# A spectral recurrence on GpSimd: 72 lanes instead of four, and its output product on VectorE

## The diff under test

Each of the 72 segments gets a partition of its own, so that the recurrence's operations have 4 or 2 elements per lane instead of 72 or 36. The layouts are changed by writing to DRAM and reading back: nine transfers on GpSimd's queue, with a wait behind eight of them. The clamps move to VectorE. The second division takes its inverse with a power on GpSimd; the last reciprocal stays on VectorE and is asked for before the second image of expert 6. TensorE turns the features (two columns each) into token rows ahead of the last expert's first output, and VectorE forms the spectral term by twelve scalar_tensor_tensor operations with a weight that is scaled early.

```diff
-        outw_rows = sb("outw_rows", [B, 2, B, C])
+        outw_rows = sb("outw_rows", [128, 2, C])
-        sE = place("sE", CHAINS, CL + 2, 2, 2, CN)
-        sprod = place("sprod", CHAINS, 2, 2, CN)
+        sa_seg = place("sa_seg", SEGS, CL)
+        sE = place("sE", SEGS, CL + 2, 2, 2)
+        sprod = place("sprod", SEGS, 2, 2)
...
+            def moved(dst, src, n):
+
+                pool.dma_start(dst, src).then_inc(s("spec_moved"), 16)
+                pool.wait_ge(s("spec_moved"), 16 * n)
+
             pool.wait_ge(s("sa_ready"), 1)
-
-            link(g.tensor_scalar(sa[:, 0:N], sa[:, 0:N], 3.0, -3.0, ALU.min, ALU.max))
-            link(g.tensor_scalar(sa[:, 0:N], sa[:, 0:N], -2.0, 0.0, ALU.add, ALU.add))
-            av = sa.rearrange("p (n l) -> p l n", l=CL)
-            shape = [CHAINS, 2, 2, CN]
+            moved(spec_a.rearrange("(p t) -> p t", p=CHAINS), sa, 1)
+            moved(sa_seg, spec_a.rearrange("(q l) -> q l", l=CL), 2)
+            shape = [SEGS, 2, 2]
             for i in range(CL):
                 new, p1, p2 = sE[:, i + 2], sE[:, i + 1], sE[:, i]
-                link(g.tensor_tensor(sprod, p1, wide(av[:, i, :].unsqueeze(1).unsqueeze(1), shape), ALU.mult))
+                link(g.tensor_tensor(sprod, p1, wide(sa_seg[:, i:i + 1].unsqueeze(2), shape), ALU.mult))
                 link(g.tensor_tensor(sprod, sprod, p2, ALU.subtract))
                 step(g.tensor_tensor(new[:, :, 0], sprod[:, :, 0], p1[:, :, 1], ALU.add))
                 link(g.tensor_tensor(new[:, :, 1], sprod[:, :, 1], p1[:, :, 0], ALU.subtract))
...
+            moved(spec_map.rearrange("(q m) -> q m", m=16), smap_seg.rearrange("q r o w i -> q (r o w i)"), 3)
+            moved(smap.rearrange("p n r o w i -> p (n r o w i)"), spec_map.rearrange("(p m) -> p m", p=CHAINS), 4)
             for n in range(CN - 1):
...
+            moved(spec_y.rearrange("(p m) -> p m", p=CHAINS), sy.rearrange("p n w i -> p (n w i)"), 5)
+            moved(sy_seg.rearrange("q w i -> q (w i)"), spec_y.rearrange("(q m) -> q m", m=4), 6)
...
-                if power is None:
-                    g.tensor_tensor(t[0], t[0], t[1], ALU.add).then_inc(s("spec_square"), 1)
-                else:
-                    link(g.tensor_tensor(t[0], t[0], t[1], ALU.add))
-                    step(g.tensor_tensor(t[4], t[0], power, ALU.pow))
+                link(g.tensor_tensor(t[0], t[0], t[1], ALU.add))
+                step(g.tensor_tensor(t[4], t[0], power, ALU.pow))
...
-            pool.dma_start(se, sd[B:CHAINS]).then_inc(s("backward_moved"), 16)
-            pool.wait_ge(s("backward_moved"), 16)
-
-            link(g.tensor_tensor(gf, sd[0:B, :, 0:N], se[:, :, 0:N][:, :, ::-1], ALU.add))
+            moved(spec_d.rearrange("z (q l) -> q z l", l=CL), sd_seg, 7)
+            both = spec_d.rearrange("z (p t) -> p z t", p=CHAINS)
+            pool.dma_start(sd, both[0:B]).then_inc(s("spec_moved"), 16)
+            moved(se, both[B:CHAINS], 9)
+
+            link(g.tensor_tensor(gf, sd[:, :, 0:N], se[:, :, 0:N][:, :, ::-1], ALU.add))
...
-            pool.wait_ge(s("spec_inverse"), 2)
+            pool.wait_ge(s("spec_inverse"), 1)
...
-                    if moe == 1 and isinstance(e, int) and (e, b) == (EXPERTS - 2, 0):
+                    if moe == 1 and isinstance(e, int) and (e, b) == (EXPERTS - 2, 1):
 
                         dve.wait_ge(s("spec_square"), 1)
-                        v.reciprocal(spec_inverses, spec_squares).then_inc(s("spec_inverse"), 1)
+                        v.reciprocal(gt[:, 0], gt[:, 2]).then_inc(s("spec_inverse"), 1)
                     parts(e, par, b)
-                    if moe == 1 and isinstance(e, int) and (e, b) == (LAST, 0):
-                        dve.wait_ge(s("spec_square"), 2)
-                        v.reciprocal(gt[:, 0], gt[:, 2]).then_inc(s("spec_inverse"), 1)
...
             expert(EXPERTS - 2, 0)
-            expert(LAST, 1)
+            hidden(pe, moe, LAST, 1, 0)
+            outputs(LAST - 1, 0, 1)
+            hidden(pe, moe, LAST, 1, 1)
             if moe == 1:
 
                 pe.wait_ge(s("feats_ready"), 1)
-                pe.wait_ge(s("moe_gelu"), 2 * EXPERTS * HC + 2 * EXPERTS * HC)
-                for i in range(NT):
-                    r = ROWS[i % 3]
+                pe.wait_ge(s("moe_gelu"), (2 * LAST + 1) * HC + 3 + 2 * EXPERTS * HC)
+                for j in range(3):
                     for z in range(2):
-                        last = mm(P[0:r, i // 2, i % 2 * C:(i % 2 + 1) * C], gf[:, z, (i % 3) * 128:(i % 3) * 128 + r],
-                                  outw_rows[:, z, i // 3, :], start=(z == 0), stop=(z == 1))
-                    last.then_inc(s("spec_o"), 1)
+                        last = mm(P[0:ROWS[j], 0, 4 * j + 2 * z:4 * j + 2 * z + 2], gf[:, z, j * 128:j * 128 + ROWS[j]], ident[0:B, 0:B],
+                                  start=True, stop=True)
+                last.then_inc(s("feats_turned"), 1)
+            outputs(LAST, 1, 0)
             outputs(LAST, 1, 1, (0, 1, 2))
             turn_y(0)
             outputs(LAST, 1, 1, (3, 4, 5))
...
-            v.tensor_scalar(sa[:, 0:N], P[0:CHAINS, 6, 0:N], rows[0:CHAINS, 6, 0:1], None, ALU.add).then_inc(s("sa_ready"), 1)
+            link(v.tensor_scalar(sa[:, 0:N], P[0:CHAINS, 6, 0:N], rows[0:CHAINS, 6, 0:1], 3.0, ALU.add, ALU.min))
+            v.tensor_scalar(sa[:, 0:N], sa[:, 0:N], -3.0, -2.0, ALU.max, ALU.add).then_inc(s("sa_ready"), 1)
...
+                link(v.tensor_tensor(outw_rows[:, :, :], outw_rows[:, :, :], rows[:, 5, :].unsqueeze(1).broadcast_to([128, 2, C]), ALU.mult))
 
             def spectral_in():
 
-                for i in range(NT):
-                    r = ROWS[i % 3]
-                    dve.wait_ge(s("spec_o"), i // 2 * 2 + 2)
-                    step(v.tensor_tensor(yn[0:r, i, 0:C], P[0:r, i // 2, i % 2 * C:(i % 2 + 1) * C], rows[0:r, 5, :], ALU.mult))
-                settle()
-                for i in range(NT):
-                    r = ROWS[i % 3]
-                    step(v.tensor_tensor(yn[0:r, i, 0:C], yn[0:r, i, 0:C], x2[0:r, i, :], ALU.add))
-                settle()
+                dve.wait_ge(s("feats_turned"), 1)
+                step(v.tensor_copy(gf_col[:, 0:2].rearrange("p j z b -> p (j z b)"), P[:, 0, 0:8]))
+                link(v.tensor_copy(gf_col[0:TXT, 2].rearrange("p z b -> p (z b)"), P[0:TXT, 0, 8:12]))
+                for z in range(2):
+                    for i in range(NT):
+                        r = ROWS[i % 3]
+                        x_ = yn[0:r, i, 0:C] if z else x2[0:r, i, :]
+                        step(v.scalar_tensor_tensor(yn[0:r, i, 0:C], outw_rows[0:r, z, :], gf_col[0:r, i % 3, z, i // 3:i // 3 + 1], x_,
+                                                    ALU.mult, ALU.add))
+                    settle()
+
                 y_out(dve, 1, 0, (1,))
                 finish(0)
                 y_out(dve, 1, 1, (1,))
```

More of the change, by code:

```diff
@@ L51 @@
 CHAINS = 2 * B
+SEGS = CHAINS * CN
 PATCH_CUTS = (0, 2, 6, 11, KP)
@@ L256, in fusion_kernel @@
         sa = place("sa", CHAINS, SL, col=shared)
-        sE = place("sE", CHAINS, CL + 2, 2, 2, CN)
-        sprod = place("sprod", CHAINS, 2, 2, CN)
+        sa_seg = place("sa_seg", SEGS, CL)
+        sE = place("sE", SEGS, CL + 2, 2, 2)
+        sprod = place("sprod", SEGS, 2, 2)
+        snorm = place("snorm", SEGS, 8)
+        smap_seg = place("smap_seg", SEGS, 2, 2, 2, 2)
         smap = place("smap", CHAINS, CN, 2, 2, 2, 2)
@@ L261, in fusion_kernel @@
         ssum = place("ssum", CHAINS, 24)
[L262 to L266, removed]
+        sy_seg = place("sy_seg", SEGS, 2, 2)
+        su = place("su", SEGS, 2)
+        sp_ = place("sp_", SEGS, CL + 1, 2)
+        st = [place(f"st{k}", SEGS, CL + 1, 2) for k in range(2)]
+        sdiv = place("sdiv", SEGS, 5, CL)
+        sd_seg = place("sd_seg", SEGS, 2, CL)
+        sd = place("sd", B, 2, SL)
         se = place("se", B, 2, SL)
@@ L269, in fusion_kernel @@
         gt = place("gt", B, 3, N)
-        spec_squares, spec_inverses = st[0][:, 0:CL, 0], sE[:, 0:CL, 0, 0]
-        powers = place("powers", CHAINS, 2, CN)
+        powers = place("powers", SEGS, 2, CL)
+        gf_col = place("gf_col", 128, 3, 2, B)
+        spec_a = nc.dram_tensor("spec_a", [CHAINS * SL], F32).ap()
+        spec_map = nc.dram_tensor("spec_map", [SEGS * 16], F32).ap()
+        spec_y = nc.dram_tensor("spec_y", [SEGS * 4], F32).ap()
+        spec_d = nc.dram_tensor("spec_d", [2, CHAINS * SL], F32).ap()
         assert cursor[0] <= ARENA - NT * C
@@ L432, in spectral @@
                 link(g.memset(ap, value))
-            link(g.memset(sE[:, 0, 0, 0, :], 1.0))
-            link(g.memset(sE[:, 1, 1, 0, :], 1.0))
+            link(g.memset(sE[:, 0, 0, 0:1], 1.0))
+            link(g.memset(sE[:, 1, 1, 0:1], 1.0))
             link(g.memset(sy[:, 0, 1, 0:1], 1.0))
+            def moved(dst, src, n):
+                pool.dma_start(dst, src).then_inc(s("spec_moved"), 16)
```

(59 more changed lines are left out.)

## The computation

```python
def bk_green_diag(a):                       # a: [2, 333], complex
    def step(c, ai):
        d = ai - 1.0 / c
        return (d, d)
    d0 = aT[0]
    _, d_rest = jax.lax.scan(step, d0, aT[1:])                 # forward
    eN = aT[-1]
    _, e_rest = jax.lax.scan(step, eN, aT[:-1], reverse=True)  # backward
    ...
    G = 1.0 / (d + e - aT)
v = jnp.clip(x @ v_w + v_b, -3.0, 3.0)
a = (-2.0 + v).astype(jnp.complex64) - 1j
G = bk_green_diag(a)
feats = clip(stack([G.real, G.imag], -1), -10.0, 10.0)
h = gelu(einsum('bnd,edf->bnef', x, w1) + b1)                  # 8 experts
y = einsum('bnef,efd->bned', h, w2) + b2
ffn_out = einsum('bne,bned->bnd', comb, y)
return ffn_out + bk_scale * (feats @ out_w + out_b)
```

## Where the time went without the edit

| | us |
|---|---|
| median time (range) | 690.27 (686.49 to 695.29) |
| the profiled execution: its time, its span | 689.32, 687.5 |
| busy over the span: TensorE, VectorE, ScalarE, GpSimd | 603.9, 442.3, 361.0, 215.1 |
| mean granted clock of TensorE | 0.907 |
| first instruction of the recurrence, last one of the features | 519.8, 667.6 |
| its 19 steps (four operations each), busy | 47.3 |
| its scan over segments (17 x 3 operations), busy | 24.7 |
| first and second complex division, start to end | 609.5 to 618.9, 628.0 to 646.4 |
| copy se<-sd: last operation ahead ends, first one behind starts | 646.4, 648.7 |
| VectorE starts scaling expert 6, second image | 644.3 |
| TensorE busy in 520 to 630 us | 109.2 of 110.0 |
| granted clock in 650 to 668, 668 to 676, 676 to 687.5 | 1.00, 0.54, 0.80 |
| products of the last expert output, second image | 674.7 to 682.4 |
| one VectorE operation of 128 x 192 on the spectral term | 0.35 |

### Its profile

How to read it: one execution, slowest core, us unless ns; L and a number is a source line. 1 busy time by engine, 2 the same in 40 slices (tenths; PEclk the granted TensorE clock), 3 DMA queues, 4 the chain that set the end, 5 groups by cost and what they waited for, 6 DMA issues and landing times.

```text
span 687.5 us, 9785 instructions
## 1 busy us (share of the span) xinstructions
PE 603.9 (88%) x3420; PEld 533.6 (78%) x3420; DVE 442.3 (64%) x886; ACT 361.0 (53%) x660; POOL 215.1 (31%) x257
## 2 busy tenths in 40 slices
PE   5897887798779888799999999985599999999897
PEld 5766575467567778688999999953477899999886
DVE  0574744446666674547866667576745987779993
ACT  0253643132476766456777666444243677775740
POOL 3001001100357755100000000010016999899850
PEclk9998997598599996979999999997679999999996
DMA  8980000800318300005433322100000633330000
GB/s 288 332 285 0 1 1 0 302 21 2 103 45 165 111 1 0 22 1 164 128 102 98 92 84 67 32 0 1 0 2 21 191 101 101 100 100 11 0 1 31
DMA packets 38153, 53.43 MB, mean 78 GB/s; under 512 B 4194, under 2 KB 29676, under 8 KB 37968
## 3 DMA queue, kind: packets, MB, share of 16 engines
q1 hardware_dynamic: 36188, 51.45, 25.7%
q10 hardware_dynamic: 1892, 1.44, 0.8%
q0 software_dynamic: 32, 0.01, 0.0%
HBM read 50.27 MB, written 3.65 MB: 78 GB/s over the span
## 4 chain that ended last, share of the span: by engine, by line
PE 58%; DVE 21%; ACT 9%; issue 5%; POOL 3%; DMA 2%; SPq 1%; ACTq 1%; POOLq 0%; DVEq 0%
PE P L760 17%; PE P L805 16%; DVE gelus L698 2%; PE P L2010 2%; PE P L1818 2%; DMA patches<-in_patches 2%; PE P L1887 2%; PE P L1930 2%; DVE hid_lo L704 2%; PE P L769 1%; DVE yn L308 1%; ACT gelus L531 1%; DVE stats L292 1%; POOL pt_lo L1016 1%; PE P L2169 1%
## 5 line engine op out<-in xcount | busy, mean ns | idle before, releaser
L320 POOL TENSOR_TENSOR rstd<-varr,neghalf 128x3 f32<-128x3 f32 (+1 forms) x22 | 17.9, 812 | 375.9 <-DVE varr L298 375.8
L531 ACT ACTIVATE gelus<-P,b1now 128x334 f32<-128x334 f32 x192 | 99.9, 539 | 63.9 <-PE P L760 61.8
L805 PE MATMUL P<-hid_hi,w_parts 128*128 128x334 f32 x576 | 121.1, 319 | 0.0
L698 DVE TENSOR_TENSOR gelus<-gelus,cwB 128x668 f32<-128x668 f32 x84 | 78.1, 946 | 51.0 <-ACT gelus L531 50.8
L805 PEld LDWEIGHTS P<-hid_hi,w_parts 128*128 128x128 f32 x576 | 95.8, 191 | 2.4 <-issue 1.9
L805 PE MATMUL P<-hid_lo,w_parts 128*128 128x334 f32 x384 | 90.9, 318 | 0.0
L704 DVE TENSOR_TENSOR hid_lo<-gelus,hid_hi 128x668 fp32r<-128x668 f32 x96 | 85.8, 941 | 3.2 <-ACT hid_hi L538 3.1
L538 ACT ACTIVATE hid_hi<-gelus 128x668 fp32r<-128x668 f32 x96 | 68.8, 756 | 25.4 <-DVE gelus L698 25.0
L1016 POOL TENSOR_TENSOR pt_lo<-pt,pt_hi 128x668 fp32r<-128x668 f32 (+1 forms) x36 | 58.9, 1637 | 40.6 <-ACT pt_hi L1175 40.6
L760 PE MATMUL P<-x_hi,w1a_hi 128*128 128x334 f32 x192 | 63.9, 333 | 2.9 <-ACT gelus L531 2.4
L805 PEld LDWEIGHTS P<-hid_lo,w_parts 128*128 128x128 f32 x384 | 66.2, 191 | 0.0
(11 more groups left out here) (316 smaller groups left out, 1178.3 us busy)
## 6 DMA issues: line engine op xcount, KB each, us to landing
raw<-in_w SPq DMA_DIRECT2D x16, 576.0 KB, 5.9
raw<-in_w SPq DMA_DIRECT2D x16, 384.0 KB, 3.6
raw<-in_w SPq DMA_DIRECT2D x32, 192.0 KB, 5.0
cwB<-cw_rows SPq DMA_DIRECT2D x28, 167.0 KB, 3.1
k_group<-k_start SPq DMA_DIRECT2D x3, 1002.0 KB, 7.0
patches<-in_patches SPq DMA_DIRECT2D x2, 1280.0 KB, 11.9
vst<-v_start SPq DMA_DIRECT2D x1, 2304.0 KB, 8.5
wqkv<-in_qkv_w SPq DMA_DIRECT2D x1, 1536.0 KB, 13.9
```

What stands on the lines that cost most here:

```text
L320: nc.gpsimd.tensor_tensor(rstd[:, t], varr[:, t], neghalf[:, t], ALU.pow).then_inc(s("ln_rstd"), 1)
L531: nc.scalar.activation(gelus[b][:, c, :], P[:, (6 * b + c) % 4, 0:NP], ACT.Gelu if moe == 0 else ACT.Gelu_apprx_tanh, bias=b1now[par][:, c ...
L698: nc.vector.tensor_tensor(both, both, weight.unsqueeze(1).broadcast_to([128, 2, NP]), ALU.mult).then_inc(s("moe_scaled"), 1)
L805: last = mm(dst, w, x_, start=False, stop=(done and n >= 3 and c == HC - 1))
```

## A guess before measuring

The prediction took TensorE to fill the second expert stage until about 630 us, then full VectorE with TensorE following. Terms 8.7 - 1.5 + 1.5 + 1 - 2, about 8 us faster, gave 682 us, between 675 and 691.

## Timing with the edit

Run time went down by 1.5%.

The kernel after the change took 677.77 us (median of four runs, 676.79 to 684.33), the kernel before, run beside it, 688.38 us. The ratio is 0.9849, with a 95% interval of 0.9800 to 0.9898: 1.5% faster, 10.6 us between the medians, where 682 us was forecast.

The account below looks back on a forecast made before the run.

Parts of the forecast that it names:

- GpSimd's chain ends some 20 us sooner, the squares near 638 us: On GpSimd in the second expert stage: the chain ends some 20 us sooner net, squares near 638 instead of 657.
- Four-lane steps: The fourfold recurrence on GpSimd: 47 us in 76 operations, put at 0.445 us each on short rows, so 34 us.
- norm, maps and first division: Part of GpSimd's chain, priced like the short recurrence operations: saves about 8 us.
- wide products and second division: Part of GpSimd's chain, priced like the short recurrence operations: saves about 15 us.
- Seven more waits on transfers cost 16 us: In GpSimd's chain: eight waits stand where one of 2.3 us stood, so seven more add 16 us, estimated.
- VectorE asks for the squares near 642 us, with a thin margin: Before expert 6's second image: VectorE asks near 642 us, 644 before, with the squares due near 638.
- The feared case: DRAM transfers take 5 us each, squares come 15 us after VectorE asks, all engines wait: 698 us; slower by over 2%, 0.04.
- Wait and product of 8.7 us become six turns of 1.5: On TensorE near the last expert output: 8.7 us of wait and product go, six two-column turns of about 1.5 return.
- 1.5 us from the clock, as the stretch behind the product runs at full speed: On TensorE near the end: the stretch at granted clock 0.54 should run at full clock, a gain of 1.5 us.
- One reciprocal less is worth 1 us, since VectorE is full: On VectorE: one of two reciprocals of 2.2 us goes, worth perhaps 1 us because VectorE is full there.
- TensorE stalls about 2 us for the twelve VectorE operations: Twelve operations of 0.35 us between VectorE's last low part and its first-turn copy make TensorE stall about 2 us.

## Looking back

### Why the prediction was right, and where its terms were off

The change made the kernel 1.5% faster (688.38 to 677.77 us, ratio 0.9849, interval 0.9800 to 0.9898). The forecast was 682 us, 8 us faster, within 2%. Of the 4.2 us between 682 and 677.8, about 1.9 come from the starting value (690.27 us was taken, 688.38 measured beside the change) and the rest from the gain, 10.6 us in place of 8. All stretches below run from VectorE's write of the recurrence's input to the end of the profiled span, in one execution of each kernel: 168.4 us before, 157.4 after.

**The main cause.** TensorE's wait for the features and their product (twelve matmuls) stood alone near the end, 8.7 us. A turning of 1.33 us replaces them and waits for nothing, because the features are now ready 10 us ahead of it (GpSimd ends at 647.9 us, the turning begins at 657.7). That is 7.4 of the 11.0 us. Another 1.9 us come from the fifteen expert products behind, which had run largely at half clock (4.3 us) and now run at full clock (2.45), and about 2.1 from TensorE no longer being held up by VectorE in the last two experts (0.8 us net of the turning); 0.3 goes to a new stall. Neither half of the change does it alone. With the new output alone the stretch was 166.6 and 166.0 us in two runs, 1.8 and 2.4 shorter; with the new recurrence alone 162.3, 6.1 shorter; with both 11.0. The cheap output pays only if the features are early: otherwise the wait stays (1.67 and 2.01 us in the two runs), TensorE's clock falls after it all the same (0.50 from 672 to 680 us in the second), and TensorE stands 0.6 to 1.0 us for VectorE.

**The second cause.** In the kernel before, VectorE's operations were stretched beside GpSimd's long ones. Three of its 128x668 operations take 2.4 to 2.6 us undisturbed; here they took up to 5.94. TensorE stood twice, 1.9 us together, for ScalarE, which between 620 and 660 us itself waited 12.8 us for VectorE:

```profile
618.99 1.60 POOL L496 TENSOR_TENSOR st<-sE,su 4x720 f32<-4x720 f32 x1
620.55 2.21 POOL L497 TENSOR_TENSOR st<-sE,su 4x720 f32<-4x720 f32 x1
...
619.84 5.94 DVE L698 TENSOR_TENSOR gelus<-gelus,cwB 128x668 f32<-128x668 f32 x3 [1.02 <-ACT gelus L531]
...
637.57 4.34 DVE L704 TENSOR_TENSOR hid_lo<-gelus,hid_hi 128x668 fp32r<-128x668 f32 x3
...
640.38 0.42 PE L760 MATMUL P<-x_hi,w1a_hi 128*128 128x334 f32 x1 [1.27 <-ACT gelus L531]
...
650.47 0.42 PE L760 MATMUL P<-x_hi,w1a_hi 128*128 128x334 f32 x1 [0.64 <-ACT gelus L531]
```

In the kernel after, ScalarE waited 0.3 us for VectorE between 620 and 660 us, and TensorE had neither of the two waits. The 2.1 us above is the remainder of the comparison; these two waits are 1.9 of it.

**Point by point.**

- *GpSimd's chain ends some 20 us sooner, the squares near 638 us.* Right in kind, short in size: they came at 631.1 us, and counted from the write of the input 24.6 us sooner (113.5 us against 138.1). Four-lane steps of 51.2 us became 35.7, start to end, 15.5 saved where 13 was forecast; norm, maps and first division gave 9.4 (forecast 8), wide products and second division 13.1 (forecast 15). The scan, left as it was, ran 2.1 us shorter.
- *Seven more waits on transfers cost 16 us.* Right: the nine transfers stand in four groups, a store and its loads, which took 4.3, 4.4, 5.4 and 5.3 us with their waits, 19.4 in all, against 2.3 for the one before, so 17.1 more. The Trainium skill, in "DMA: Bandwidth & Descriptors", Anatomy of one DMA, gives such a transfer a fixed cost of about 2.0 us; by that rule eight waits are 16 us, an estimate. The trace agrees for six of the eight (1.9 to 2.3 us from issue to what follows); a pair of loads under one wait took 2.7 and one store 3.2, and all eight together 18.5.
- *VectorE asks for the squares near 642 us, with a thin margin.* It came to its reciprocal at 636.7 us, 5.7 us after they were ready; both were sooner than forecast. The feared case, 5 us for each transfer, was not near: the longest took 3.2.
- *Wait and product of 8.7 us become six turns of 1.5.* Right: 1.33, without a wait.
- *1.5 us from the clock, as the stretch behind the product runs at full speed.* Right in size (1.9). Either the product, or the wait with the turning behind it, was enough to bring the clock down. With the product kept and its wait gone, the granted clock fell from 1.00 to 0.50 with TensorE busy 2.00 of 2.00 us. With the product gone, and a wait of 1.67 us ahead of a turning of 1.67 us, it fell to 0.50 too. The change takes away both, and the clock stayed at 1.00 from 650 to 668 us.
- *One reciprocal less is worth 1 us, since VectorE is full.* This step missed the main part of its cause. With a reciprocal of 2.27 us put back in the changed kernel the stretch stayed at 157.4 us, so the relief does not need its absence. Relief came from GpSimd's side: eleven unused 4x720 products added late on GpSimd made the stretch 169.1 us, with 2.3 us for each 128x668 operation of VectorE, and the same elements as 72x40 left it at 157.4. The sum had no term for this. It was worth about 2.1 us in the changed kernel; with the recurrence alone TensorE came 2.8 us sooner to the same place, but some 0.6 of the 0.7 between them is idle time of TensorE in the first 40 us of the stretch, long before the last experts. The added load is denser than the old one had been, so its 11.7 us prices the mechanism, not the gain.
- *TensorE stalls about 2 us for the twelve VectorE operations.* Too large: 0.34 us. VectorE ended its last low part at 661.5 us, when TensorE was halfway through the last expert's first output, and did the twelve operations (to 665.9 us) under that output and the fifteen products behind it, which ended at 666.1; only its copy (to 666.4) was waited for.

The sum was 8.7 - 1.5 + 1.5 + 1 - 2 = 7.7; measured it is 8.7 - 1.3 + 1.9 + 2.1 - 0.3 = 11.1. The mis-sized terms are VectorE's relief (1 forecast, 2.1 measured) and the stall (2 forecast, 0.3 measured). What was not seen behind the first is that operations of GpSimd and VectorE exclude each other, so that long ones on one engine lengthen those of the other; the second follows at least in part, as VectorE was done with its low part earlier.

The Trainium skill says this in "SBUF — State Buffer", Who interferes with whom: a VectorE instruction with two SBUF inputs and a GpSimd instruction that reads SBUF cannot run at once, and the later one waits for the whole of the other. The trace agrees: with the eleven products added, 2.45 us for each 4x720 on GpSimd and 2.3 us for each 128x668 on VectorE, where they take 1.60 and 0.85 undisturbed; each is near the sum of the two.

What stays open: how much of the 2.1 us is owed to shorter operations and how much to the wide ones' lying some 14 us earlier, since the recurrence brings both; a run with the old wide operations moved earlier was not made. Nor was the kernel before run with one reciprocal less. VectorE had no idle time there, so a share of the relief may still be the reciprocal's.

### What to carry to other kernels

Where GpSimd works beside a VectorE that is nearly full, look at the length of each GpSimd operation and not only at its busy share: 2,880 elements on four lanes held VectorE up for about 1.5 us at a time and cost the kernel 11.7 us, and the same number on 72 lanes cost it nothing. Spreading a chain over lanes paid here with 17 us of extra transfers in it, because what counted was that its end came early enough for the consumer to be moved off the end of the kernel. A consumer made cheap without its input made early gained about 2 us of 11; judge such halves together.

### What the runs showed of the hardware

- A GpSimd operation and a VectorE operation with two SBUF inputs alternate: with both queues full, 4x720 took 2.45 us and 128x668 took 2.3, against 1.60 and 0.85 undisturbed. GpSimd suffers too: a sum of 4x4 took 0.19 us with VectorE idle and 0.7 to 0.9 beside it, and the same multiply of 2x666 took 2.12 us in one kernel, 2.9 in others and 6.49 in the kernel after.
- TensorE's clock fell to the lower level during 24 short matmul records with a contraction over two rows, with the engine shown as busy throughout: granted clock 1.00, 0.58, 0.50 in successive 2 us windows. The turning, twelve records in 1.33 us with no wait ahead, did not bring it down (1.00 from 650 to 668 us); with a wait of 1.67 us ahead of it, the clock fell to 0.63 and then 0.50.
- The time of GpSimd's power went by elements per lane: 0.57 us for 72x1, 3.22 for 4x18, 3.39 for 72x19.
- Executions of one kernel differ by their early stages. The write of the recurrence's input began between 512.1 and 525.1 us in the profiled executions, while the stretch behind it came out at 157.4 us in three kernels that should agree.
